# Router logits inside the norms, experts chosen by maxima, second expert weights fetched earlier

## What was changed

The logits of a unit are made inside the norm, one unit behind the turning; they are copied and turned back one unit later still, and the copy to `sel` ends the norm's block. `route` becomes `choose`, which has no matmuls of its own. For top1 and top2 the ranking over pairs is replaced by maxima with ties broken by a falling count; the grouped choice keeps its ranking. The second weights of top1 are fetched in its norm, those of top2 at the start of the long convolution; the grouped layer's router weights and shared weights are fetched in its norm.

```diff
+                def logits_of(u):
+                    if u == 0:
+                        pe.wait_ge(logits.loaded, 16 * logits.n_loads)
+                    pe.wait_ge(dve_out, u + 1)
+                    pe.nop(nofuse=True)
+                    pe.wait_ge(act_out, u + 1)
+                    pe.nop(nofuse=True)
+                    logits.multiply(nc, pe, xT, u)
...
                     ins.then_inc(made, 1)
+                    if logits is not None:
+                        if u >= 1:
+                            logits_of(u - 1)
+                        if u >= 2:
+                            logits.turn_back(nc, pe, ident, u - 2)
+                if logits is not None:
+                    logits_of(NU - 1)
+                    logits.turn_back(nc, pe, ident, NU - 2)
+                    logits.turn_back(nc, pe, ident, NU - 1)
...
+                if logits is not None:
+                    act.wait_ge(logits.loaded, 16 * logits.n_loads)
                 for u in range(NU):
                     normalise(u)
                     if u >= 1:
                         take(u - 1)
+                    if u >= 2 and logits is not None:
+                        logits.copy(nc, act, u - 2)
                 take(NU - 1)
+                if logits is not None:
+                    logits.copy(nc, act, NU - 2)
+                    logits.copy(nc, act, NU - 1)
...
+class Logits:
...
+    def multiply(self, nc, pe, xT, u):
+        if u >= 2:
+            pe.wait_ge(self.copied, u - 1)
+        for k in range(KC):
+            ins = nc.tensor.matmul(self.logit_ps[u % 2][:, 0:UNIT], self.wg_sb[:, k, :], xT[:, k, u * UNIT:(u + 1) * UNIT],
+                                   start=(k == 0), stop=(k == KC - 1))
+        ins.then_inc(self.ready, 1)
+
+    def copy(self, nc, act, u):
+        act.wait_ge(self.ready, u + 1)
+        if u >= 2:
+            act.nop(nofuse=True)
+            act.wait_ge(self.turned, u - 1)
...
+            ins = nc.scalar.activation(self.logitT[:, u % 2, :], self.logit_ps[u % 2][:, 0:UNIT], self.squash)
+        ins.then_inc(self.copied, 1)
+
+    def turn_back(self, nc, pe, ident, u):
+        pe.wait_ge(self.copied, u + 1)
+        for t in range(UT):
+            ins = nc.tensor.transpose(self.v_ps[:, u * UT + t, :], self.logitT[:, u % 2, t * TT:(t + 1) * TT],
+                                      ident[0:self.E, 0:self.E])
+        ins.then_inc(self.turned, 1)
...
+class PickFirst:
...
+    def first_of(self, nc, st, v, w, top, hot):
+        wide = list(v.shape)
+        is_top, most = w["is_top"][:], w["most"][:]
+        st.then(nc.vector.reduce_max(top, v, AX.X))
+        st.then(nc.vector.tensor_tensor(is_top, v, top.unsqueeze(2).broadcast_to(wide), ALU.is_equal))
+        st.then(nc.vector.tensor_tensor(is_top, is_top, w["back"][:].unsqueeze(1).broadcast_to(wide), ALU.mult))
+        st.then(nc.vector.reduce_max(most, is_top, AX.X))
+        st.then(nc.vector.tensor_tensor(hot, is_top, most.unsqueeze(2).broadcast_to(wide), ALU.is_equal))
...
     def run(self, nc, dve, st, v, w, asked, answered):
...
-        rank_of(nc, st, v[:], before[:], w["gt"][:], w["ge"][:], w["rank"][:])
-        st.then(nc.vector.tensor_scalar(w["keep"][:], w["rank"][:], 1.5, None, ALU.is_lt))
...
+        self.first_of(nc, st, mine, w, w["top"][:], hot)
+        nc.vector.tensor_tensor(w["fall"][:], mine, w["top"][:].unsqueeze(2).broadcast_to(wide), ALU.subtract).then_inc(asked, 1)
+        st.then(nc.vector.scalar_tensor_tensor(out=rest, in0=hot, scalar=self.FAR, in1=mine, op0=ALU.mult, op1=ALU.add))
+        self.first_of(nc, st, rest, w, w["top2"][:], hot2)
...
+        w2_sb, w2_loaded = w2_there if w2_there is not None else (L.sb("w2", [P, E, FT * C]), L.sem("w2_loaded"))
...
+                if w2_there is None:
+                    sp.dma_start(w2_sb[:], w2.rearrange("e p n -> p e n")).then_inc(w2_loaded, 16)
...
                 for s in range(W1_DEEP):
                     fetch_w1(s, s)
-                sp.dma_start(w2_sb[:], w2.rearrange("e p n -> p e n")).then_inc(w2_loaded, 16)
...
             sp.dma_start(G[:], d["a3_G"]).then_inc(G_loaded, 16)
+            w2_load(sp)
```

More of the change, by code:

```diff
@@ L147, in _, with layer_norm @@
                                         base=0, pattern=[[-1, P]], channel_multiplier=1)
-def layer_norm(core, name, xT, rms_gain=None, keep=None, beside=None, rows=None, peak=None, clears=None):
+def layer_norm(core, name, xT, rms_gain=None, keep=None, beside=None, rows=None, peak=None, clears=None, logits=None):
     nc, h, ident = core.nc, core.h, core.ident
@@ L165, in layer_norm @@
             "steps", "pool_steps", "var_ready", "rate_ready", "dve_normed", "act_normed", "made", "dve_out", "act_out", "kept"))
+        if logits is not None:
+            logits.place(L)
         if rows is not None:
@@ L252, in _ @@
                     take(NU - 1)
+                if logits is not None:
+                    dve.wait_ge(logits.turned, NU)
+                    V.tensor_copy(logits.v[:], logits.v_ps[:])
             @block.gpsimd
@@ L320, in _, with __init__, load, place @@
                         take(u - 1)
+                    if u >= 2 and logits is not None:
+                        logits.copy(nc, act, u - 2)
                 take(NU - 1)
+                if logits is not None:
+                    logits.copy(nc, act, NU - 2)
+                    logits.copy(nc, act, NU - 1)
+class Logits:
+    def __init__(self, L, v, wg, bg, squash):
+        self.v, self.wg, self.bg, self.squash = v, wg, bg, squash
+        E = self.E = v.shape[2]
+        self.wg_sb = L.sb("wg", [P, KC, E])
+        self.bg_sb = L.sb("bg", [E, 1])
+        self.loaded = L.sem("wg_loaded")
+        self.n_loads = 1 + (bg is not None)
+    def load(self, sp):
+        sp.dma_start(self.wg_sb[:], self.wg).then_inc(self.loaded, 16)
+        if self.bg is not None:
+            sp.dma_start(self.bg_sb[:], self.bg).then_inc(self.loaded, 16)
+    def place(self, L):
+        self.logitT = L.sb("logitT", [self.E, 2, UNIT])
+        self.logit_ps = [L.ps(f"logit_ps{s}", [self.E, BANK]) for s in range(2)]
+        self.v_ps = L.ps("v_ps", [TT, NT, self.E])
+        self.ready, self.copied, self.turned = (L.sem(n) for n in ("logit_ready", "logit_copied", "logit_turned"))
+    def multiply(self, nc, pe, xT, u):
[10 more added lines that the diff above has]
+            act.wait_ge(self.turned, u - 1)
+        if self.bg is not None:
+            ins = nc.scalar.activation(self.logitT[:, u % 2, :], self.logit_ps[u % 2][:, 0:UNIT], ACT.Identity, bias=self.bg_sb[:, 0:1])
+        else:
+            ins = nc.scalar.activation(self.logitT[:, u % 2, :], self.logit_ps[u % 2][:, 0:UNIT], self.squash)
[6 more added lines that the diff above has]
+        ins.then_inc(self.turned, 1)
@@ L622, in _, with choose @@
                         spectrum_imaginary()
[L625 to L641, removed]
+def choose(core, name, v, pick, beside):
+    nc = core.nc
     E = v.shape[2]
     with Layer(core, name) as L:
-        wg_sb, bg_sb, loaded = early if early is not None else route_loads(L, E)
-        logitT = L.sb("logitT", [E, 2, UNIT])
-        before = L.sb("before", [TT, E, E])
         work = pick.buffers(L, E)
[L648 to L657, removed]
+        table, loaded, steps, act_ready, act_asked = (L.sem(n) for n in ("table", "loaded", "steps", "act_ready", "act_asked"))
         with nc.Block() as block:
@@ L662, in _ @@
             def _(sp):
-                if early is None:
-                    start_route_loads(sp, wg_sb, bg_sb, wg, bg, loaded)
                 pick.load(sp, work, loaded)
-                if beside is not None:
-                    beside.on_sp(sp)
+                beside.on_sp(sp)
             @block.gpsimd
             def _(pool):
[L671 to L674, removed]
@@ L675, in _ @@
-                if beside is not None:
-                    beside.on_pool(pool)
+                pick.on_pool(nc, pool, work, table)
+                beside.on_pool(pool)
             @block.tensor
             def _(pe):
[L680 to L694, removed]
@@ L695, in _ @@
-                if beside is not None:
-                    beside.on_pe(pe)
+                beside.on_pe(pe)
             @block.scalar
             def _(act):
[L700 to L709, removed]
@@ L719, in _ @@
                 dve.wait_ge(table, 2)
[L720 to L723, removed]
+                if pick.loads:
+                    dve.wait_ge(loaded, 16 * pick.loads)
+                pick.run(nc, dve, st, v, work, act_asked, act_ready)
 def rank_of(nc, st, v, before, gt, ge, rank):
@@ L737, in rank_of, with load, tables, on_pool @@
     st.then(nc.vector.reduce_sum(rank.rearrange("p t e -> p (t e)"), gt, AX.X))
-class PickTop1:
-    loads, asks_act, on_logits = 0, False, None
-    def __init__(self, ranks=None):
+class PickFirst:
+    loads, squash = 0, ACT.Copy
+    def load(self, sp, w, loaded):
+        pass
+    def tables(self, L, E):
```

(105 more changed lines are left out.)

12 lines of the change are left out of this document (5 added, 7 removed).

## The computation

```python
def _L0_ffn_ref(x, Wg, bg, W1, b1, W2, b2):        # top1
    logits = xf @ Wg + bg
    idx = jnp.argmax(jax.nn.softmax(logits, axis=-1), axis=-1)
    h = jax.nn.gelu(jnp.einsum('th,ehi->tei', xf, W1) + b1, approximate=False)
    y = jnp.einsum('tei,eih->teh', h, W2) + b2     # the row of expert idx is taken

def _L2_ffn_ref(hidden_states, gate_w, bias_e, up_w, down_w, shared_up, shared_down):
    scores = jax.nn.sigmoid(x2 @ gate_w.T)
    # scores + bias: 2 of 4 groups by their two best, then 4 of 16 experts
    # weights scaled to a sum of 2.5
    shared = relu2(x2 @ shared_up.T) @ shared_down.T
    return routed + shared

def _L3_ffn_ref(hidden_states, router_w, w1, b1, w2, b2):   # top2
    router_logits = jnp.einsum('bth,eh->bte', x, router_w)
    topk_values, topk_indices = jax.lax.top_k(router_logits, 2)
    topk_weights = jax.nn.softmax(topk_values, axis=-1)
    h1 = jax.nn.gelu(jnp.einsum('bth,efh->btef', x, w1) + b1, approximate=False)
    expert_outputs = jnp.einsum('btef,ehf->bteh', h1, w2) + b2
```

## Baseline

| | |
|---|---|
| median of three runs | 3485.82 us |
| profiled execution | 3481.46 us |
| its span | 3479.7 us |
| mean granted clock of TensorE | 0.921 |
| PE, DVE, ACT, POOL busy | 85%, 52%, 39%, 27% |

### One profiled run, no edit

How to read it: one execution, slowest core, us unless ns; L and a number is a source line. 1 busy time by engine, 2 the same in 40 slices (tenths; PEclk the granted TensorE clock), 3 DMA queues, 4 the chain that set the end, 5 groups by cost and what they waited for, 6 DMA issues and landing times. The chain is left out here.

```text
span 3479.7 us, 59915 instructions
## 1 busy us (share of the span) xinstructions
PE 2966.9 (85%) x20300; PEld 2120.8 (61%) x20301; DVE 1796.6 (52%) x3140; ACT 1351.8 (39%) x2240; POOL 939.6 (27%) x1055
## 2 busy tenths in 40 slices
PE   8797583899999598887898879899998963999997
PEld 6565372667676343365555545566665423999996
DVE  5444434788888639744555556144446745111111
ACT  3354143454544439532443433333333020333332
POOL 0102173666666200002222212100000830333332
PEclk9898695999999799998999989999999976999998
DMA  2000362000000000000000000000000024666665
GB/s 98 16 0 20 107 195 74 2 2 2 2 2 2 28 0 0 0 0 15 1 0 0 0 1 12 6 12 9 9 9 27 2 81 169 179 181 181 181 181 155
DMA packets 68313, 170.58 MB, mean 49 GB/s; under 512 B 11167, under 2 KB 42864, under 8 KB 57749
## 3 DMA queue, kind: packets, MB, share of 16 engines
q1 hardware_dynamic: 50901, 139.96, 11.9%
q0 software_dynamic: 17280, 28.85, 4.3%
HBM read 138.81 MB, written 34.06 MB: 50 GB/s over the span
## 5 line engine op out<-in xcount | busy, mean ns | idle before, releaser
L872 DVE SCALAR_TENSOR_TENSOR h<-f2ex_y_ps,f_sel,h 125x256 f32 x512 | 212.4, 478 | 279.5 <-PE f2ex_y_ps L830 279.0
L1400 PE MATMUL f3ex_hid_ps<-f3ex_xT,f3ex_w_now 128*128 128x128 f32 x2240 | 265.6, 278 | 17.3 <-DMA f3ex_w<-in_f_w_dram 16.6
L1400 PEld LDWEIGHTS f3ex_hid_ps<-f3ex_xT,f3ex_w_now 128*128 128x128 f32 x2240 | 265.0, 194 | 21.4 <-issue 17.9
L1412 PE MATMUL f3ex_y_ps<-f3ex_w,f3ex_hidT 128*128 x1120 | 253.2, 379 | 0.0
L818 PE MATMUL f2ex_hid_ps<-f_xT,f2ex_w 128*128 x512 | 227.5, 587 | 9.3 <-DMA f2ex_w<-in_f_w_dram 9.3
L830 PE MATMUL f2ex_y_ps<-f2ex_w,f2ex_hid 128*125 128x256 f32 x1024 | 231.5, 379 | 0.0
L830 PEld LDWEIGHTS f2ex_y_ps<-f2ex_w,f2ex_hid 128*125 128x125 f32 x1024 | 191.9, 187 | 55.0 <-ACT f2ex_hid L855 28.9
L1484 ACT ACTIVATE f3ex_hidT<-f3ex_hid_ps,f_b 128x128 f32<-128x128 f32 x560 | 156.3, 376 | 171.4 <-PE f3ex_hid_ps L1400 171.0
L1412 PEld LDWEIGHTS f3ex_y_ps<-f3ex_w,f3ex_hidT 128*128 128x128 f32 x1120 | 207.4, 190 | 25.3
L3401 DVE COPY_PREDICATED m_a<-m_inside,m_a_ps 128x1024 f32<-128x1024 int32 x128 | 193.9, 1579 | 32.9 <-PE m_a_ps L3177 32.2
L1378 POOL DMA_INDIRECT f_y_rows<-f3ex_y,f_target x70 | 111.0, 1585 | 330.3 <-DVE f3ex_y L1459 327.4
(11 more groups left out here) (617 smaller groups left out, 6498.9 us busy)
## 6 DMA issues: line engine op xcount, KB each, us to landing
f3ex_w_now<-in_f_w_dram SPq DMA_DIRECT2D x70, 1024.0 KB
f0ex_w_now<-in_f_w_dram SPq DMA_DIRECT2D x40, 256.0 KB, 3.1
f3ex_w<-in_f_w_dram SPq DMA_DIRECT2D x1, 8192.0 KB, 28.3
f2ex_w<-in_f_w_dram SPq DMA_DIRECT2D x32, 128.0 KB, 2.1
f_x_rows<-f0p_keep SPq DMA_DIRECT2D x1, 4000.0 KB
m1ln_got<-f_y_rows SPq DMA_DIRECT2D x8, 500.0 KB
f_y_rows<-h SPq DMA_DIRECT2D x1, 4000.0 KB
f_x_rows<-f3p_keep SPq DMA_DIRECT2D x1, 4000.0 KB
```

The lines of the kernel that those rows point to most:

```text
L872: ins = nc.vector.scalar_tensor_tensor(out=mine, in0=y, scalar=weight, in1=mine, op0=ALU.mult, op1=ALU.add)
L1400: ins = nc.tensor.matmul(hid_ps[at % 2][m // PER][:, m % PER, :], w1_now[:, at % W1_DEEP, k * F + m * P:k * F + (m + 1) * P], xT[:, at % 2 ...
L1412: ins = nc.tensor.matmul(y_ps[s][:], hidT[:, s, m, :], w2_sb[:, ds(e, 1), m * C:(m + 1) * C].rearrange("p a f -> p (a f)"), start=(m == 0) ...
```

## A guess before measuring

It took waits between engines, not one full engine, as the bound. Gains of top1 20, top2 28.5 and grouped 5, less 3 for waits, gave 50 us: 3436 us, range 3418 to 3457.

## Measured

Faster: a run takes 1.7% less time than it did.

The changed kernel took 3426.53 us (median of four runs, 3420.34 to 3428.81) against 3483.62 us for the kernel before in the same comparison. The ratio is 0.983, with a 95% interval of 0.9818 to 0.9841. Compared a second time, beside other runs of the kernel before (median 3483.28 us), it took 3421.5 us (median of five runs), ratio 0.9819 (0.9804 to 0.9833).

The account below looks back on a forecast made before the run.

Parts of the forecast that it names:

- the norms with their logits: Norm stages: TensorE becomes the limit, some 33 us where 21 stood; gain 8 us each in top1 and top2, grouped 5.
- the second weights: Expert loops: TensorE's waits for second weights go, about 16 us in top2 and 6.5 us in top1.
- the store of the rows: Top1: the later store of normalised rows, over 30 us at 121 GB/s, may just reach the experts' start; 2 us off.
- the shared expert of the grouped layer: Grouped layer: it keeps TensorE busy and outlasts the ranking, so only its earlier start counts, about 5 us.
- a tail on top: End of each norm: 2 us more after the eight units with logits, two of about 6 us and six of about 3.5.
- the way to the other side: Norms: gaps keep TensorE at half clock, each over 50 us, handshakes add 15 us per layer; about 3500 us; slower 0.02.
- The waits for router weights: Start of each norm: ScalarE waits for router weights, perhaps 1 us each, 3 us taken off in all.
- The maxima: Choice in top1 and top2: 2.29 us passes become 0.42 us; net 7.5 us in top1, 4.5 us in top2.

## Review

### Why the prediction was right, and where it was off

The forecast was 3436 us, between 3418 and 3457; the kernel took 3426.5 us, and 3421.5 us in a second comparison, against 3484 us before. The direction and the range held. The sum was 50 us where 57 to 62 us came, and this rests partly on errors that cancel: by the stretches of the first profile, the norms with their logits and the second weights gave 23 us more than forecast, while the convolution, the store of the rows and the shared expert of the grouped layer took back 9 us more than forecast.

**The main cause** is that the router's logits no longer follow the norm, but are made by TensorE between the units of the norm. From the norm's first instruction to all logits took 46.1 us in top1 and 46.2 us in top2 before, and takes 31.5 us in each now (31.8 and 33.3 us in a second profile of the same kernel); the shared expert of the grouped layer starts 9.3 us sooner after its norm begins. With the logits made in the same block but after the last unit, the kernel took 3454.0 us: 27 to 32 us of the 57 to 62 us hang on the overlap alone, and the stretches agree (11.8, 11.6 and 4.1 us, and about 1 us in the shared expert). Another 3 us or so in each of top1 and top2 (46.1 and 46.2 to 43.3 and 43.1 us) came with the logits in the norm's block, without any overlap.

**The size of this term was wrong by a factor of nearly two.** The forecast left 8 us of gain each in top1 and top2 and 5 us in the grouped layer; the stretches gave 14.6, 14.7 and 9.3 us. That TensorE would become the limit of the norm, and run mostly at full clock in it, was right. The step that failed is the length of the norm with logits in it: two units of 6 us at half clock and six of 3.5 us were assumed, with a tail on top. In fact a unit starts every 3.3 us (1.07 us turning, 1.84 us logits, 0.60 us turning back, each beginning just before the one ahead ends). No second unit was slow, and at most the first: its logits took 1.84 us, their time at full clock, in top1 and top2 of the first profile, but 2.97 us in the grouped layer and 3.10 us in top2 of the second profile. The clock is part of the gain: in top1 the norm alone had a granted clock of 0.57, with idle time before each unit; with logits in the gaps it is 0.90. With the logits put after it the norm of top2 was at 0.50 throughout, its turnings at 1.90 us for eight instead of 1.07 us. So the way to the other side that the forecast named, norms of over 50 us at half clock and about 3500 us in all, did not come. The Trainium skill, page "TensorE: Matmul & The Clock Gate", section "What's actually happening", says that the throttled state is the default and activity releases it; the 0.50 of the norm with gaps and the 0.90 of the norm without them agree with that.

**The waits for router weights were charged too high.** 3 us were taken off for ScalarE's wait at the start of each norm. In top2 ScalarE's first normalising began 2.2 us after the norm's first instruction, where it was 2.1 us before the change (2.6 us in the second profile); in top1 and the grouped layer it began 0.1 us later than before. So the three waits cost 0.3 to 0.6 us together.

**The maxima: the stretch was right, the time was not.** 7.5 us were forecast for top1 and 4.5 us for top2; the choice got shorter by 7.6 and 4.4 us, with passes of 0.42 us for those of 2.29 us. The Trainium skill, page "VectorE: DVE Perf Modes", section "The TRN2 errata — SBUF-src ops pay a fixed extra latency per instruction", gives (N + 151) / 0.96 ns for a float32 `tensor_tensor` add over N numbers. An estimate by it is 0.424 us at 256 and 2.291 us at 2048; the passes of that kind in the traces took 0.43 and 2.29 us. In the whole time less is seen. With the ranking put back the kernel took 3426.9 us, 0.4 to 5.4 us more; with the maxima alone in the kernel before, the ratio was 0.9982 (0.9972 to 0.9992), 3 to 10 us gained of the 15 us by which its two choices shortened. In the changed kernel part of this is known: the experts of top1 then wait for the store. Stages that no kernel touches differ by 11 us between profiles (1522.1 to 1533.0 us in eight of them), which is why one profile cannot settle it; but medians of nine and fourteen runs average over that, and still miss 5 to 12 us. In both comparisons the kernel with the maxima had the lower mean granted clock (0.918 against 0.9205; 0.927 and 0.929 in the changed kernel against 0.930 with the ranking back), though in the stretch that went from 14.0 to 4.9 us in top1 TensorE did nothing and was granted 0.53, so that its going should have raised the mean. Whether the clock in other stages is what takes the gain back, the runs leave open.

**The store of the rows was a true term, at twice the size.** 2 us were taken off; the stretch from slots to experts in top1 grew by 4.1 us, of which 3.6 us are a wait of SyncE for the store. With the ranking back, 9.3 us longer, this wait was gone and the stretch 3.9 us shorter. A transfer of 4 MB at 121 GB/s takes over 30 us; before, 70 us passed from the norm's end (341 us) to the experts' first tile (410.8 us), and now 44 us pass (349.8 to 393.7 us), of which the store, issued at 351.6 us, takes most. It uses a DMA share of 0.34. The Trainium skill, page "DMA: Bandwidth & Descriptors", section "Why a DMA increments its semaphore by 16 and not by 1", says that a transfer runs on the largest number of engines up to 16 that divides its slowest dimension on both sides. For 125 partitions an estimate by that rule is 5 of 16 engines, or 0.31; the measured share of 0.34 is near it.

**Second weights: right gain, one cost missed.** 16 us in top2 and 6.5 us in top1 were forecast; the loops got 18.0 and 6.9 us shorter. The forecast had no term for what the 8 MB fetch does to the convolution, and that stretch grew by 5.6 us (2.4 to 5.6 us over the four profiles, of three kernels, in which the fetch is issued right behind the tables). Small tables issued ahead of it landed later, and VectorE's first product waited 5.15 us for one, where it had waited 1.44 us before. With the fetch issued only once the last table had landed, the kernel took 3416.2 us, the first product waited 1.66 us and the stretch took 137.5 us, as before the change (137.9 us). With both fetches back in the loops the kernel took 3447.0 us. The Trainium skill, page "DMA: Bandwidth & Descriptors", section "Queues, rings and completion order", says that on each DMA engine descriptors are consumed in ring order, but that a later one may finish its write before an earlier one. In the trace of the changed kernel being first in the queue did not protect a table: two later transfers and 7 us stood between its issue and that of the large one.

### What to carry to other kernels

Look for stretches in which an engine is busy but idles before every unit, with its clock at the lower level: work that a later stage does on the same units fits there, and brings the clock up too, so price it by its duration at full clock, but for a first unit that may still run at half. When a serial stretch is shortened, list the transfers that were hidden behind it; each needs its own time in what is left. A large fetch moved to an idle stage should wait until the small transfers that the stage starts with have landed. A shorter stretch is not yet a shorter kernel: untouched stages move by as much between two profiles, and a gain of a few microseconds is to be credited only from the medians of many runs.

### What the runs showed of the hardware

- Filling TensorE's gaps of 0.6 to 1.1 us in the norm raised its granted clock from 0.50 (logits after the norm) to 0.90 (logits inside; 0.85 in a second profile), and the same eight turnings from 1.90 to 1.07 us.
- An 8 MB fetch issued 1.8 us after the last of several small ones slowed those ahead of it in the same queue, and took 40.3 us itself. Issued at 2670.18 us, after they had landed, it took 22.0 us; all transfers together moved 428 and 237 GB/s in the two windows that hold its last 16 us:

```profile
2676.00:2686.00 10.00, 10.00 (x25) 4.43 (x24) 7.57 (x11) 2.08 (x4) 8.74 (x7) 1.00 1.01 428
2686.00:2696.00 10.00, 10.00 (x25) 4.40 (x24) 7.46 (x10) 2.08 (x4) 9.09 (x7) 1.00 0.56 237
```

- One program's recurrent mix took 609.2 us in one execution and 615.5 us in another, with a granted clock of 0.91 and 0.89.
